# Pool's subtractions and additions done by VectorE in a two-layer Strassen-like float32 kernel

## The edit

The operations that Pool does are done by VectorE, with the same operands; Pool keeps the two iotas at the start. In VectorE's list they stand in this place: the rests of x after the rests of right (at the step they had), the sums of right quarters and S1 to S4 after the mask, and the addition of the masked change one step earlier than before (offset 9, not 10). The sums T1 to T4 are spread over steps 1 to 3 of their block in place of 0 to 3.

```diff
 
         @block.gpsimd
         def _(pool):
-            def x_rests(g, q):
-                pool.wait_ge(x_hi_ready, quad_no(g, q) + 1)
-                nc.gpsimd.tensor_tensor(x_lo[:, q % 2, :], piece_of(q), x_hi[:, q % 2, :].bitcast(F32), ALU.subtract
-                                        ).then_inc(x_lo_ready, 1)
-
-            def residual(g, q):
-                pool.wait_ge(masked_ready, quad_no(g, q) + 1)
-                nc.gpsimd.tensor_tensor(piece_of(q), piece_of(q), masked[:], ALU.add).then_inc(x1_ready, 1)
-
...
-            def body(g):
-                for n in range(n_tiles(g)):
-                    for group, q in quads_at(g, n, -2):
-                        x_rests(group, q)
-                    for group, q in quads_at(g, n, 10):
-                        residual(group, q)
-                    if known(g, 0):
-                        for i in range(BUILDS):
-                            if 0 <= n - build_step_of(i) < 4:
-                                make_sums(i, n - build_step_of(i))
-                        continue
-                    for pair in range(KPAIRS):
-                        if n == 17 + 2 * pair:
-                            s3(g, pair)
-                            s1(g, pair)
-                        if n == 24 + 4 * pair:
-                            s2(g, pair)
-                        if n == 25 + 4 * pair:
-                            s4(g, pair)
-
             nc.gpsimd.iota(iota[:], [[1, CHUNK]], base=0, channel_multiplier=0,
                            allow_small_or_imprecise_dtypes=True).then_inc(iota_ready, 1)
             nc.gpsimd.iota(part[:], [[0, 1]], base=0, channel_multiplier=1,
                            allow_small_or_imprecise_dtypes=True).then_inc(iota_ready, 1)
...
-            body(GROUPS - 1)
 
         @block.scalar
         def _(sc):
@@ -900,6 +803,71 @@
             def rest(out_, whole, head):
                 return nc.vector.tensor_tensor(out_, whole, head.bitcast(F32), ALU.subtract)
 
+            def x_rests(g, q):
+                ve.wait_ge(x_hi_ready, quad_no(g, q) + 1)
+                rest(x_lo[:, q % 2, :], piece_of(q), x_hi[:, q % 2, :]).then_inc(x_lo_ready, 1)
+
+            def residual(g, q):
+                ve.wait_ge(masked_ready, quad_no(g, q) + 1)
+                nc.vector.tensor_tensor(piece_of(q), piece_of(q), masked[:], ALU.add).then_inc(x1_ready, 1)
+
+            def difference(i, to, whole, part_):
+                return nc.vector.tensor_tensor(built[:, i % 2, to], built[:, i % 2, whole], built[:, i % 2, part_],
+                                               ALU.subtract)
+
+            def make_sums(i, step):
+
+                k, j, done = i // 2, i % 2, 3 * i
+                if step == 0:
+                    ve.wait_ge(build_loaded[i % 2], DMA * (i // 2 + 1))
+                    if i < 2 * KH and k // (CHUNK // P) == j:
+                        at = k % (CHUNK // P) * P
+                        for quarter in (B11, B22):
+                            piece = built[:, i % 2, quarter, at:at + P]
+                            nc.vector.tensor_tensor(piece, piece, ident[:], ALU.add).then_inc(build_diag_ready, 1)
+                elif i == 2 * KH:
+                    if step == 1:
+                        nc.vector.tensor_tensor(built[:, i % 2, 0:2], built[:, i % 2, 0:2], built[:, i % 2, 2:4],
+                                                ALU.subtract).then_inc(build_ready, 1)
+                elif step == 1:
+                    if k // (CHUNK // P) == j:
+                        ve.wait_ge(build_diag_ready, 2 * (k + 1))
+                    difference(i, T1, B12, B11).then_inc(build_step, 1)
+                    difference(i, T3, B22, B12).then_inc(build_step, 1)
+                elif step == 2:
+                    ve.wait_ge(build_step, done + 1)
+                    difference(i, T2, B22, T1).then_inc(build_step, 1)
+                else:
+                    ve.wait_ge(build_step, done + 3)
+                    difference(i, T4, B21, T2).then_inc(build_ready, 1)
+
+            def s3(g, pair):
+                if pair == 0:
+                    if known(g, 1):
+                        builds_stored(ve)
+                    ve.wait_ge(x1t_ready, quad_no(g, QUADS - 2))
+                nc.vector.tensor_tensor(quarter_of("S3", pair), quarter_of("A11", pair), quarter_of("A21", pair),
+                                        ALU.subtract).then_inc(s3_ready, 1)
+
+            def s1(g, pair):
+                if pair == 0:
+                    ve.wait_ge(x1t_ready, quad_no(g, QUADS))
+                nc.vector.tensor_tensor(quarter_of("S1", pair), quarter_of("A21", pair), quarter_of("A22", pair),
+                                        ALU.add).then_inc(s1_ready, 1)
+
+            def s2(g, pair):
+                if pair > 0:
+                    ve.wait_ge(left_ready, slice_no(g, 2 * KPAIRS + pair - 1) + 1)
+                    ve.wait_ge(s4_ready, KPAIRS * (g - 1) + pair)
+                ve.wait_ge(s3_ready, KPAIRS * (g - 1) + pair + 1)
+                nc.vector.tensor_tensor(quarter_of("S2", pair), quarter_of("A22", pair), quarter_of("S3", pair),
+                                        ALU.subtract).then_inc(s2_ready, 1)
+
+            def s4(g, pair):
+                ve.wait_ge(s2_ready, KPAIRS * (g - 1) + pair + 1)
+                nc.vector.tensor_tensor(quarter_of("S4", pair), quarter_of("A12", pair), quarter_of("S2", pair),
+                                        ALU.subtract).then_inc(s4_ready, 1)
+
             def session(g, c):
                 n = GROUP * g + c
                 keep = channel_mask[:, bass.ds(n, 1)]
@@ -1057,6 +1025,8 @@
                         add_identity(*after)
                     if to is not None and is_split(*to):
                         right_rests(*to)
+                    for group, q in quads_at(g, n, -2):
+                        x_rests(group, q)
                     for half, end in enumerate(SIDE_ENDS):
                         if n == end + 3:
                             ve.wait_ge(gate_step, GATE_STEPS * (2 * g + half) + 1)
@@ -1070,6 +1040,21 @@
                             act_rests(group, q, h)
                     for group, q in quads_at(g, n, 8):
                         mask(group, q)
+                    if known(g, 0):
+                        for i in range(BUILDS):
+                            if 0 <= n - build_step_of(i) < 4:
+                                make_sums(i, n - build_step_of(i))
+                    else:
+                        for pair in range(KPAIRS):
+                            if n == 17 + 2 * pair:
+                                s3(g, pair)
+                                s1(g, pair)
+                            if n == 24 + 4 * pair:
+                                s2(g, pair)
+                            if n == 25 + 4 * pair:
+                                s4(g, pair)
+                    for group, q in quads_at(g, n, 9):
+                        residual(group, q)
                     for group, q, i in ve_turns_at(g, n):
                         turn_pair(group, q, i)
                     if known(g, 0) and n in (44, 46, 48):
@@ -1094,10 +1079,12 @@
                                     ).then_inc(table_step, 1)
             ve.wait_ge(table_step, 2)
             session(0, 0)
+            x_rests(0, 0)
             ve.wait_ge(w2_loaded, 2 * DMA)
             nc.vector.tensor_copy(w2_hi[:], w2_raw[:]).then_inc(table_step, 1)
             ve.wait_ge(table_step, 3)
             rest(w2_lo[:], w2_raw[:], w2_hi[:]).then_inc(w2_ready, 1)
+            x_rests(0, 1)
             ve.wait_ge(consts_loaded, 2 * DMA)
             for t in range(CHUNKS):
                 nc.vector.tensor_scalar(length_left[:, :, t], lengths_all[:], float(t * CHUNK), None, ALU.subtract
@@ -1114,8 +1101,11 @@
                     act_head(0, q, 1)
                     for h in range(HALVES):
                         act_rests(0, q, h)
+                if q + 2 < FIRST_QUADS:
+                    x_rests(0, q + 2)
                 if 0 < q <= FIRST_QUADS:
                     mask(0, q - 1)
+                    residual(0, q - 1)
                 if q >= 4:
                     copy_turned(q - 4)
                 if q == 4:
```

## What the kernel has to compute

```python
# layer 0: x = x + cond0(x)
cmask = (arange(C)[None, :] < channel_counts[:, None])
xm = x * cmask[:, :, None]
h = gelu(einsum('bct,bch->bht', xm, W_sess[session_ids]) + b_sess[session_ids][:, :, None])
out = einsum('bht,hs->bst', h, W2) + b2[None, :, None]
x = x + out * (arange(T)[None, :] < seq_lens[:, None])[:, None, :]
# layer 1: x = x + cond1(x)
base = einsum('btd,od->bto', x, W)
logits = einsum('btd,ed->bte', x, Wr) + one_hot(language_ids) * 5.0
topw, topi = top_k(logits, 2); gates = scatter(softmax(topw), topi)
h = einsum('btd,erd->bter', x, A)
x = x + base + 2.0 * einsum('bter,bte,eor->bto', h, gates, B)
```

## Where the time went without the edit

| what | value |
|---|---|
| median of 3 runs | 1967.22 us (1964.42 to 1967.32) |
| profiled execution, its own time | 1968.79 us |
| its span | 1967.0 us |
| TensorE matmul busy | 1888.6 us (96%), 8696 instructions |
| VectorE busy | 1560.8 us (79%), 2554 instructions |
| ScalarE busy | 1038.1 us (53%) |
| Pool busy | 673.5 us (34%), 455 instructions |
| Pool, x_lo, 128 times | 183.4 us, 1433 ns each |
| Pool, x plus the masked change, 128 times | 193.6 us, 1513 ns each |
| Pool, sums of right quarters, 64 times | 105.0 us, 1655 ns each |
| Pool, S1 to S4, 4 x 28 times | 182.1 us, 1569 to 1722 ns each |

### One profiled run, no edit

The page is one execution under the profiler, slowest core; times in us unless marked ns, Lnnn a source line. Parts: engine busy times, 40 slices in busy tenths (PEclk is TensorE's granted clock), DMA queues, the critical chain, the costliest instruction groups (busy, mean ns, idle before and its releaser), DMA issues. The chain is left out here.

```text
span 1967.0 us, 26599 instructions
## 1 busy us (share of the span) xinstructions
PE 1888.6 (96%) x8696; PEld 1546.8 (79%) x8696; DVE 1560.8 (79%) x2554; ACT 1038.1 (53%) x1805; POOL 673.5 (34%) x455
## 2 busy tenths in 40 slices
PE   6898899999999999999999999999999999999998
PEld 4776777777878888878888788878888788887887
DVE  7898888768677797888788897888878888888434
ACT  5565556756666455544555445544555445653331
POOL 4565665243221532216222261215322261223100
PEclk9899999999999999999999999999999999999999
DMA  3767777778888877887767867878767867778787
GB/s 128 241 227 247 263 272 255 233 270 260 280 299 301 261 230 229 261 259 244 247 219 246 304 202 234 279 227 266 245 204 261 280 223 250 231 236 280 265 269 260
DMA packets 173787, 491.21 MB, mean 250 GB/s; under 512 B 19794, under 2 KB 24018, under 8 KB 165330
## 3 DMA queue, kind: packets, MB, share of 16 engines
q1 hardware_dynamic: 173650, 489.52, 75.7%
HBM read 407.13 MB, written 82.31 MB: 249 GB/s over the span
## 5 line engine op out<-in xcount | busy, mean ns | idle before, releaser
L901 DVE TENSOR_TENSOR right<-raw,right 128x512 fp32r<-128x512 f32 x616 | 517.5, 846 | 311.3 <-ACT right L801 308.2
L1152 PE MATMUL main_ps<-right,left 128*128 128x512 f32 x1824 | 735.2, 403 | 9.1 <-issue 4.8
L1154 PE MATMUL main_ps<-right,left 128*128 128x512 f32 x1824 | 716.4, 393 | 0.0
L1153 PE MATMUL main_ps<-right,left 128*128 128x512 f32 x1824 | 715.5, 392 | 0.0
L801 ACT CAST right<-raw 128x512 fp32r<-128x512 f32 x616 | 379.3, 620 | 509.7 <-PE main_ps L1154 302.7
L652 POOL TENSOR_TENSOR x_lo<-rows,x_hi 128x512 fp32r<-128x512 f32 x128 | 183.4, 1433 | 727.5 <-ACT x_hi L762 727.4
L1152 PEld LDWEIGHTS main_ps<-right,left 128*128 128x128 f32 x1824 | 345.0, 189 | 78.7 <-issue 15.1
L1154 PEld LDWEIGHTS main_ps<-right,left 128*128 128x128 f32 x1824 | 344.3, 189 | 76.6
L1153 PEld LDWEIGHTS main_ps<-right,left 128*128 128x128 f32 x1824 | 345.9, 190 | 63.4
L657 POOL TENSOR_TENSOR rows<-rows,masked 128x512 f32<-128x512 f32 x128 | 193.6, 1513 | 353.2 <-DVE masked L936 353.2
L966 DVE STREAM_TRANSPOSE x1t<-rows 32x256 f32<-32x256 f32 x656 | 285.8, 436 | 11.8 <-POOL rows L657 1.2
(11 more groups left out here) (96 smaller groups left out, 2170.0 us busy)
## 6 DMA issues: line engine op xcount, KB each, us to landing
right<-right_kept SPq DMA_DIRECT2D x360, 512.0 KB, 5.2
raw<-w SPq DMA_DIRECT2D x320, 256.0 KB, 4.3
raw<-right_sums SPq DMA_DIRECT2D x256, 256.0 KB, 4.5
out<-acc SPq DMA_DIRECT2D x64, 512.0 KB, 8.6
rows<-x SPq DMA_DIRECT2D x31, 1024.0 KB, 7.4
right_kept<-right SPq DMA_DIRECT2D x60, 512.0 KB, 4.5
sums<-w SPq DMA_DIRECT2D x16, 1024.0 KB, 6.1
right_sums<-sums SPq DMA_DIRECT2D x16, 1024.0 KB, 5.8
```

The costliest lines, as they stand in the source:

```text
L901: return nc.vector.tensor_tensor(out_, whole, head.bitcast(F32), ALU.subtract)
L1152: nc.tensor.matmul(out_, left_hi, right_hi, start=start, stop=False, skip_group_check=resumed)
L1153: nc.tensor.matmul(out_, left_hi, right_lo, start=False, stop=False, skip_group_check=resumed)
L1154: return nc.tensor.matmul(out_, left_lo, right_hi, start=False, stop=stop, skip_group_check=resumed)
```

## Measured

Change in run time: -0.76%.

The changed kernel takes 1951.5 us (1950.9 to 1952.5, 4 runs) against 1967.2 us: a ratio of 0.9924, interval 0.9907 to 0.9941. The span of the profiled execution is 1949.9 us. VectorE's busy time goes from 1560.8 to 1538.0 us although it does 449 more instructions, TensorE's from 1888.6 to 1881.7, Pool's from 673.5 to 0.9.

What follows compares the result with a forecast made beforehand. TensorE was taken to bound the steady groups but not the first. Early latency gains of at most 28 us plus about 10 before and 10 after, cut to 17 in all, gave 1950 us, between 1929 and 1968.

Steps and rivals of the forecast that it cites:

- That Pool stretches VectorE: VectorE's rests run stretched beside Pool, 846 ns for right and 1026 for activations, against 686 with Pool idle.
- That VectorE's busy time would hardly change: Over the whole run, VectorE's busy time goes only from 1561 to about 1590 us.
- The terms given: VectorE's busy time: about 296 us added by large operations, 186 returned by unstretched rests, 60 to 80 by other operations.
- That the gain is latency of the activations' rest in the first groups: In the first two groups an unstretched act_lo is ready sooner; 17 us in all.
- the discount: DMA and ScalarE keep part of at most 28 us (100 to 330 us) plus 10 before, 10 after; 17 remain.
- That the steady groups would give under 3 us: In the steady groups TensorE is busy 198.05 of 200 us (800 to 1000 us), so under 3 us is gained.
- The trap that had been named as the other way out: VectorE's in-order queue delays results, TensorE waits in eight groups, about 2.5 us more each: 1987 us; slower 0.13.
- The way, faster: The whole kernel becomes faster, chance 0.76, against 0.11 for within 0.2% and 0.13 for slower.

## Review

### Why the prediction was right in the total and wrong in the stages

**What the outcome rests on.** The kernel became 0.8% faster (1967.2 to 1951.5 us) because Pool no longer holds VectorE up in the first two of the eight groups. The mark by which this is told is the same VectorE operation in every kernel, `gated`, the second of its kind in a group and late in it. Up to the mark of group 1 the changed kernel gains 33.5 us, and from there to that of group 7 it gives back 16.4. Shown for the gain: when Pool did operations that nobody reads at the old places of x_lo, the masked sums and the right sums beside the changed kernel, up to the end of group 1, the same mark moved from 577.6 to 650.7 us and the time rose to 2016.2 us. How the 33.5 us divide between the end of the hold-ups and shorter handoffs between the engines is not shown. Shown for the loss: with the moved operations given back to Pool from group 2 on, a group went from 232.0 back to 228.4 us, and the kernel took 1935.6 us (ratio 0.9857, against 0.9924 for the change).

**That Pool stretches VectorE: right.** The forecast was that subtractions of 846 and 1026 ns would go to 686; they went to 688 and 685. The Trainium skill, "GPSIMD Engine Reference", section Specifications, says that Pool shares its SBUF interfaces with VectorE, in contention with VectorE instructions that use a two-port mode or two SBUF inputs. The traces here agree on the two inputs: in the kernel before, the two-input rests of right and of the activations that began beside Pool took 1.35 and 1.64 us on average instead of 0.69 and 0.68, transposes with one input took 436 ns either way, and additions with one of their inputs in PSUM 678 ns beside Pool and 680 without it. No run here shows the two-port mode.

**That VectorE's busy time would hardly change: right in kind, the size off.** About 1590 us were forecast and 1538.0 measured. The terms given add up to 1591 to 1611 us, so the forecast was their low end. They charged the full 686 ns for each of 432 large operations; back to back such operations begin some 0.61 us apart, since their rows overlap. With every row counted in full, VectorE's time rises by 14.3 us; with overlaps counted once, as busy time is, it falls by 22.8 (worked out from the traces), so the overlap makes some 37 of the 52 us missed.

**That the gain is latency of the activations' rest in the first groups: right, but sized at half.** The forecast was 17 us in all, out of at most 28 us in the stretch from 100 to 330 us and some 10 before and 10 after it. Measured were 33.5 us up to the mark of group 1: the matmuls of that stretch give 21.5 us of it, those before them 3.6 and those after them the other 8.4 (worked out from the traces). TensorE's wait for act_lo in its layer-0 products fell from 34.7 to 14.6 us up to the mark. The step that failed is the discount: DMA and ScalarE were to keep 31 of the 48 us, and 14.5 were not gained, with the DMA share rising from 0.74 to 0.78. The contention is dearest there, since early VectorE does almost nothing but two-input operations (460 of its 491 us): it took on 189 operations and was busy 46.7 us less.

**That the steady groups would give under 3 us: wrong.** They lost 16.4. The trap that had been named as the other way out, in-order results late on a full VectorE, did happen, at 3.0 to 3.6 us in each of the four intervals from group 2 to group 6 instead of the 2.5 us put on it, and it was held to be an alternative to the gain and not a part of the same outcome. Two things were overlooked. In the later groups part of VectorE's time is transposes and additions from PSUM, and beside those Pool's work was free: a two-input operation was under way in 60% of Pool's busy time there, against 84% early. There VectorE took on 240 operations and was busy 21.8 us more. And one stretch of 24 us was already 98% full, and TensorE, idle for only 9.3 of 1144 us before, had nothing to win and now waited for x_lo, gated and the accumulator additions: its waits grew from 8.1 to 17.9 us. That the moved work causes this loss is shown; that transposes and the full stretches make it one is read from the traces and not tested by a run. The groups had been averaged: the return per moved operation was worked out for the whole run, where the two stages have opposite signs.

**The total, 1950 us against 1951.5, is right by luck, because two errors cancel**: 16 us too little gain early and 16 us of loss not seen later. The way, faster, was forecast for the right reason.

**Which of the moved work counts.** With the sums of right quarters alone on VectorE, the kernel took 1950.7 us (ratio 0.9929): as good as the whole change. The later loss comes mainly with x_lo and the masked sums together: with those two back on Pool from group 2 on a group took 228.8 us instead of 232.0 and the kernel 1936.6 us (ratio 0.9841). With x_lo alone back it took 1954.9 us (0.9954) and with S1 to S4 alone back 1956.4 (0.9944), both no better than the change: each takes one named wait of TensorE away, and another comes in its place, as Pool again stretches VectorE's operations. Between the kernel with x_lo back and the one with the masked sums back as well, a group goes from 232.2 to 228.8 us, so the masked sums weigh heavily there; what they cost by themselves, with x_lo on VectorE, stays open.

### What to carry to other kernels

Price an offload to Pool by what VectorE does at that moment: in the first two groups, where 84% of Pool's time lay beside VectorE operations with two SBUF inputs, doing 189 more operations left VectorE 46.7 us less busy, while beside transposes or additions from PSUM a Pool operation cost it nothing. Work out the swap stage by stage, since one answer can be right in the first groups and wrong in the later ones: the two fastest kernels here, 1935.6 and 1936.6 us (ratios 0.9857 and 0.9841), moved x_lo and the masked sums in the first two groups only. When a trace names the result that TensorE waits for, ask what fills the queue ahead of it before you move that one operation.

### What was not expected of the hardware

- The hold lasts until the Pool operation ends: in the kernel before, two rests of VectorE that began beside Pool ended 0.54 and 0.55 us after Pool's operations, at 1.77 and 1.78 us instead of 0.68, and even a small operation, `gated`, goes from 0.43 to 1.41 us where the rest of x on Pool began 0.16 us ahead of it. Who begins first counts: in the kernel before, where `gated` began 0.33 us ahead of that Pool operation, it took 0.42 us and Pool's took 1.86 instead of 1.29.
- The stream transposes are immune: 436 ns with Pool at work (154 of them) and 436 ns without (502).
- TensorE's mean granted clock up to the mark of group 1 rose from 0.96 to 0.98 of its full 2.4 GHz, in the run in which it also idled 22.7 us less there; its busy time fell by 10.7 us, nearly a third of the 33.5. With the operations that nobody reads on Pool it idled 87.7 us up to the same mark, its mean granted clock was 0.93 and its busy time 563.0 us.
